# Stacked score products for two of four batches, one gate bias a batch, a third norm one step sooner, and filling products in the head

**Profiler page.** The page is one execution under the profiler, slowest core; times in us unless marked ns, Lnnn a source line. Parts: engine busy times, 40 slices in busy tenths (PEclk is TensorE's granted clock), DMA queues, the critical chain, the costliest instruction groups (busy, mean ns, idle before and its releaser), DMA issues.

```text
span 233.7 us, 4257 instructions
## 1 busy us (share of the span) xinstructions
PE 216.4 (93%) x1160; PEld 117.4 (50%) x1160; DVE 180.3 (77%) x466; ACT 155.0 (66%) x311; POOL 158.2 (68%) x211
## 2 busy tenths in 40 slices
PE   6759889999999989799999899999999999999983
PEld 2514566867787655344544344444444444444431
DVE  4567988977897756799885989976889876768771
ACT  2348476886786669576779676676666766776661
POOL 1678997998776417888653877666685665555561
PEclk9999999999998899999999999999999999999998
DMA  5896000000000257752055567045467063466301
GB/s 176 288 420 247 4 0 1 1 3 0 0 4 0 68 137 169 179 146 39 11 164 126 126 127 181 1 141 134 126 151 205 31 169 93 105 180 158 112 3 45
DMA packets 12361, 24.94 MB, mean 107 GB/s; under 512 B 1234, under 2 KB 2228, under 8 KB 12340
## 3 DMA queue, kind: packets, MB, share of 16 engines
q1 hardware_dynamic: 12340, 24.69, 38.1%
HBM read 23.38 MB, written 1.31 MB: 106 GB/s over the span
## 4 chain that ended last, share of the span: by engine, by line
PE 54%; POOL 11%; issue 5%; ACT 2%; DVE 1%; POOLq 0%; DVEq 0%
PE bank L486 15%; PE bank L487 15%; PE bank L488 15%; POOL side_lo L1626 7%; PE bank L596 2%; POOL w_lo L1517 2%; PE bank L556 1%; PE bank L609 1%; PE bank L627 1%; PE bank L728 1%; ACT prob_t L864 1%; PE bank L617 0%; PE bank L581 0%; PE bank L580 0%; POOL rstd L1482 0%
## 5 line engine op out<-in xcount | busy, mean ns | idle before, releaser
L1626 POOL TENSOR_TENSOR side_lo<-prob_t,side_hi 128x512 f16<-128x512 f32 x67 | 77.6, 1159 | 42.0 <-ACT side_hi L993 40.4
L1361 DVE SCALAR_TENSOR_TENSOR bank<-bank,fb,score 128x512 f32<-128x512 f32 x63 | 47.6, 755 | 13.7 <-PE bank L488 12.4
L993 ACT ACTIVATE side_hi<-prob_t 128x512 f16<-128x512 f32 x67 | 42.0, 628 | 24.0 <-DVE prob_t L1370 23.8
L985 ACT ACTIVATE score<-bank,fb 128x512 f32<-128x512 f32 x68 | 46.3, 681 | 14.6 <-PE bank L488 13.7
L486 PE MATMUL bank<-xt_hi,w_hi 128*128 128x512 f16 x136 | 51.6, 379 | 0.0
L487 PE MATMUL bank<-xt_lo,w_hi 128*128 128x512 f16 x136 | 51.5, 379 | 0.0
L488 PE MATMUL bank<-xt_hi,w_lo 128*128 128x512 f16 x136 | 51.5, 379 | 0.0
L1370 DVE TENSOR_TENSOR prob_t<-bank,cw_all 128x512 f32<-128x512 f32 x63 | 43.6, 692 | 6.5
L486 PE MATMUL bank<-side_hi,w_hi 128*128 128x512 f16 (+1 forms) x69 | 26.0, 377 | 3.7 <-POOL side_lo L1626 3.5
L488 PE MATMUL bank<-side_hi,w_lo 128*128 128x512 f16 (+1 forms) x69 | 25.9, 376 | 0.0
L487 PE MATMUL bank<-side_lo,w_hi 128*128 128x512 f16 (+1 forms) x69 | 25.9, 376 | 0.0
(11 more groups left out here) (165 smaller groups left out, 365.8 us busy)
## 6 DMA issues: line engine op xcount, KB each, us to landing
cw_all<-cw_scratch SPq DMA_DIRECT2D x24, 512.0 KB, 6.2
cw_all<-cw_scratch SPq DMA_DIRECT2D x8, 384.0 KB, 5.1
w_raw<-w_in SPq DMA_DIRECT2D x3, 960.0 KB, 10.0
x<-x_in SPq DMA_DIRECT2D x4, 256.0 KB, 8.2
cw_all<-cw_scratch SPq DMA_DIRECT2D x8, 128.0 KB, 2.8
fside<-fside_in SPq DMA_DIRECT2D x1, 768.0 KB, 9.3
y_out<-x SPq DMA_DIRECT2D x3, 256.0 KB, 6.5
att<-att_in SPq DMA_DIRECT2D x1, 512.0 KB, 5.0
```

Source lines behind the costliest of these rows:

```text
L985: nc.scalar.activation(silu[:, par, :], bank[2 * par][:, :], ACT.Silu, bias=cols(fb, FB_B1 + j, 1)).then_inc(silu_ready, 1)
L993: nc.scalar.activation(h_hi[:, (b + r) % HBUFS, :], h_v[:, (b + r) % 2, :], ACT.Copy).then_inc(h_hi_ready, 1)
L1361: nc.vector.scalar_tensor_tensor(h_u[:, :], h_u[:, :], cols(fb, FB_B3 + j, 1), silu[:, par, :], ALU.add, ALU.mult).then_inc(u_ready, 1)
L1626: nc.gpsimd.tensor_tensor(h_lo[:, at, :], h_v[:, (b + r) % 2, :], h_hi[:, at, :], ALU.subtract)\
```

**Old kernel.**

| | before |
|---|---|
| time, median of 3 | 234.95 us (233.33 to 235.33) |
| the profiled execution | 235.44 us, span 233.7 us |
| busy share of TensorE / VectorE / ScalarE / GpSimd | 93 / 77 / 66 / 68 % |
| scores of tile 8, 9, 12, 13, 14, 15 begin at | 46.94, 50.86, 63.39, 66.66, 70.20, 76.13 us |
| one score, query or expert product of 512 columns, as recorded | 0.38 us, the next one 0.21 us after |
| TensorE before the transposes of batch 1 (17.99 us) | idle 1.97 us, ended by ScalarE's normalisation |
| the chain that ended last, by engine | PE 54%, POOL 11%, issue 5%, ACT 2%, DVE 1% |

**Computes.**

```python
# x (4, 512, 128), context (4, 32, 128), 16 heads of 8 columns, 32 experts of 64, top 4
q, k, v = heads(layernorm(x) @ Wq.T + bq), heads(ctx @ Wk.T + bk), heads(ctx @ Wv.T + bv)
scores = einsum("bhqd,bhkd->bhqk", q, k) / sqrt(8)
scores = where(mask == 0, -1e9, scores) + fside          # (4, 16, 512, 32)
x = x + tanh(g_xattn) * (softmax(scores) @ v @ Wo.T + bo)
xf = layernorm(x)
p = softmax(xf @ gw + gb)        # 32 experts in 8 groups: best 4 groups, best 4 experts -> cw
y = sum_e cw[:, e] * ((silu(xf @ w1[e] + b1[e]) * (xf @ w3[e] + b3[e])) @ w2[e] + b2[e])
z = silu(xf @ sw1 + sb1) * (xf @ sw3 + sb3) @ sw2 + sb2
out = x + tanh(g_ffn) * (y + z)
```

**Modification.** For batches 2 and 3 the three score products are laid on top of each other: the high query half, the low half and the high half again are copied by small transfers into 96 rows (3 x 32) for each group of four heads, and the keys likewise (high, high, low), then spread over four heads by GpSimd. Four products of 96 rows and 128 columns a tile then stand for three of 128 rows and 512 columns. The query halves are kept for two batches only. VectorE no longer spreads the high keys of batches 2 and 3. The gate's bias enters the logits by one product a batch instead of four (for the norms that are `soon`). The norm of the third batch (n = 2) stands one step sooner, and so do GpSimd's low halves of queries 1 and 2; ScalarE scales query 1 ahead of that step's exponential. Eight filling products stand ahead of the transposes of batch 1.

```diff
+CROWS = HPC * HD
+STACK = 3 * CROWS
+STACKED_FROM = 2
...
-            for n, later in ((2, 3), (3, 2)):
+            for n, later in ((2, 2), (3, 2)):
...
+            def stack_keys():
+                sp.wait_ge(k_stack_cleared, 1)
+                sp.wait_ge(k_step, 3)
+                for s, part in enumerate((k_hi, k_hi, k_lo)):
+                    for g in range(CHUNKS):
+                        sp.dma_start(k_stack[s * CROWS:(s + 1) * CROWS, g, :],
+                                     part[g * CROWS:(g + 1) * CROWS, STACKED_FROM * KEYS:BATCHES * KEYS]).then_inc(k_stacked, 16)
+
+            def stack_queries(b):
+                sp.wait_ge(q_hi_ready, b + 1)
+                for s in (0, 2, 1):
+                    if s == 1:
+                        sp.wait_ge(q_lo_ready, b + 1)
+                    part = q_lo if s == 1 else q_hi
+                    for g in range(CHUNKS):
+                        sp.dma_start(q_stack[s * CROWS:(s + 1) * CROWS, b % 2, g, :],
+                                     part[g * CROWS:(g + 1) * CROWS, b % 2, :]).then_inc(q_stacked[b], 16)
+
+            stack_keys()
+            for b in range(STACKED_FROM, BATCHES):
+                stack_queries(b)
...
+                if soon(n):
+                    nc.tensor.matmul(product_bank(n)[:, 0:TE].rearrange("p (t e) -> p t e", t=TPB), bo_pick[:, :],
+                                     bo_rows[:, DIM:DIM + EXPERTS].unsqueeze(1).to_broadcast([2 * KEYS, TPB, EXPERTS]),
+                                     start=True, stop=True)
                 for t in range(TPB):
                     out = cols(product_bank(n), t, EXPERTS)
                     th, tl = cols(xt_hi, b * TPB + t), cols(xt_lo, b * TPB + t)
-                    if soon(n):
-                        nc.tensor.matmul(out, bo_pick[:, :], bo_rows[:, DIM:DIM + EXPERTS], start=True, stop=False)
-                    nc.tensor.matmul(out, th, gw_hi[:, :], start=not soon(n), stop=False)
-                    nc.tensor.matmul(out, th, gw_lo[:, :], start=False, stop=False)
-                    mm = nc.tensor.matmul(out, tl, gw_hi[:, :], start=False, stop=True)
+                    nc.tensor.matmul(out, th, gw_hi[:, :], start=not soon(n), stop=False, skip_group_check=soon(n))
+                    nc.tensor.matmul(out, th, gw_lo[:, :], start=False, stop=False, skip_group_check=soon(n))
+                    mm = nc.tensor.matmul(out, tl, gw_hi[:, :], start=False, stop=True, skip_group_check=soon(n))
...
-                if t.place == 0:
+                if t.place == 0 and t.batch < STACKED_FROM:
                     pe.wait_ge(q_hi_ready, t.batch + 1)
                     pe.wait_ge(q_lo_ready, t.batch + 1)
                     pe.wait_ge(kbd_hi_ready, t.batch + 1)
                     pe.wait_ge(kbd_lo_ready, t.batch + 1)
+                elif t.place == 0:
+                    pe.wait_ge(q_stacked[t.batch], 16 * 3 * CHUNKS)
+                    pe.wait_ge(kbd_stacked, t.batch - STACKED_FROM + 1)
...
-                nc.tensor.matmul(bank[t.par][:, :], ident16[:, :], cols(side_lo, t.place, HK), start=False, stop=False)
-                split_product(bank[t.par][:, :], cols(q_hi, t.n), cols(q_lo, t.n), cols(kbd_hi, t.batch, HK),
-                              cols(kbd_lo, t.batch, HK), start=False).then_inc(score_psum, 1)
+                nc.tensor.matmul(bank[t.par][:, :], ident16[:, :], cols(side_lo, t.place, HK), start=False,
+                                 stop=t.batch >= STACKED_FROM)
+                if t.batch < STACKED_FROM:
+                    split_product(bank[t.par][:, :], cols(q_hi[:, t.batch, :], t.place), cols(q_lo[:, t.batch, :], t.place),
+                                  cols(kbd_hi, t.batch, HK), cols(kbd_lo, t.batch, HK), start=False).then_inc(score_psum, 1)
+                    return
+                for g in range(CHUNKS):
+                    mm = nc.tensor.matmul(cols(bank[t.par], g), cols(q_stack[:, t.batch % 2, g, :], t.place),
+                                          kbd_stack[0:STACK, t.batch - STACKED_FROM, g, :], start=False, stop=True,
+                                          skip_group_check=True)
+                mm.then_inc(score_psum, 1)
...
+                    keep_warm(8, bank[2])
                     norm_transpose(1)
...
+                if n >= 2:
+                    act.wait_ge(score_psum, TPB * (n - 1))
+                nc.scalar.activation(q_hi[:, n % 2, :], qf[:, n % 2, :], ACT.Copy).then_inc(q_hi_ready, 1)
...
+                if (c, r) == (FIRST_C, 3):
+                    query_scale(1)
                 exps(Tile(c, r, 0))
                 if (c, r) == (FIRST_C, 2):
                     bounds(2, MASK_CUT, TILES * KEYS)
                     sides_hi(3)
-                if (c, r) == (FIRST_C, 3):
-                    query_scale(1)
...
+            nc.vector.tensor_reduce(own_head[:, :], a("head_of_row").rearrange("p (g h) -> p h g", g=CHUNKS), AXX, ALU.add)\
+                .then_inc(own_ready, 1)
...
-            KEYS_AT = {(FIRST_C, 3): 1, (0, 3): 2, (1, 3): 3}
+
+            SECOND_KEYS_AT = FIRST_C, 3
...
+            def keys_stack_apart(b):
+                if b == STACKED_FROM:
+                    pool.wait_ge(k_stacked, 16 * 3 * CHUNKS)
+                    pool.wait_ge(own_ready, 1)
+                at = b - STACKED_FROM
+                keys = k_stack[:, :, at * KEYS:(at + 1) * KEYS]
+                nc.gpsimd.tensor_tensor(
+                    kbd_stack[:, at, :, :].rearrange("p g (h k) -> p g h k", h=HPC),
+                    keys.unsqueeze(2).to_broadcast([P, CHUNKS, HPC, KEYS]),
+                    own_head[:, :].unsqueeze(1).unsqueeze(3).to_broadcast([P, CHUNKS, HPC, KEYS]), ALU.mult)\
+                    .then_inc(kbd_stacked, 1)
...
-            QUERY_LO_AT = {(0, 0): 1, (0, 3): 2, (1, 2): 3}
+            QUERY_LO_AT = {(-1, 3): 1, (0, 2): 2, (1, 2): 3}
...
-                    keys_lo_apart(KEYS_AT[c, r])
+                    (keys_lo_apart if KEYS_AT[c, r] < STACKED_FROM else keys_stack_apart)(KEYS_AT[c, r])
```

More of the change, by code:

```diff
@@ L103, in program @@
         k_hi, k_lo = sb("k_hi", [P, BATCHES * KEYS], F16), sb("k_lo", [P, BATCHES * KEYS], F16)
-        kbd_hi = sb("kbd_hi", [P, BATCHES * HK], F16)
-        kbd_lo = sb("kbd_lo", [P, BATCHES * HK], F16)
+        kbd_hi = sb("kbd_hi", [P, STACKED_FROM * HK], F16)
+        kbd_lo = sb("kbd_lo", [P, STACKED_FROM * HK], F16)
+        k_stack = sb("k_stack", [P, CHUNKS, (BATCHES - STACKED_FROM) * KEYS], F16)
+        kbd_stack = sb("kbd_stack", [P, BATCHES - STACKED_FROM, CHUNKS, P], F16)
+        q_stack = sb("q_stack", [STACK, 2, CHUNKS, SEQ], F16)
+        own_head = sb("own_head", [P, HPC], F32)
         v_rep = sb("v_rep", [P, BATCHES * DIM], F32)
@@ L122, in program @@
         qf = sb("qf", [P, 2, SEQ], F32)
-        q_hi, q_lo = sb("q_hi", [P, TOKENS], F16), sb("q_lo", [P, TOKENS], F16)
+        q_hi, q_lo = sb("q_hi", [P, 2, SEQ], F16), sb("q_lo", [P, 2, SEQ], F16)
         score = sb("score", [P, TPB, HK], F32)
@@ L196, in program @@
             sem("xn_ready"), sem("xt_psum"), sem("xt_hi_ready"), sem("xt_lo_ready"))
+        k_stack_cleared, k_stacked, own_ready, kbd_stacked = (
+            sem("k_stack_cleared"), sem("k_stacked"), sem("own_ready"), sem("kbd_stacked"))
+        q_stacked = [sem(f"q_stacked{b}") for b in range(BATCHES)]
         q_psum, qf_ready, q_hi_ready, q_lo_ready = (
@@ L826, in query_scale @@
                 act.wait_ge(qf_ready, n + 1)
-                nc.scalar.activation(cols(q_hi, n, SEQ), qf[:, n % 2, :], ACT.Copy).then_inc(q_hi_ready, 1)
+                if n >= 2:
+                    act.wait_ge(score_psum, TPB * (n - 1))
+                nc.scalar.activation(q_hi[:, n % 2, :], qf[:, n % 2, :], ACT.Copy).then_inc(q_hi_ready, 1)
             def bounds(step, lo, hi):
@@ L1150, in _ @@
             dve.wait_ge(q_hi_ready, 1)
-            nc.vector.tensor_tensor(cols(q_lo, 0, SEQ), qf[:, 0, :], cols(q_hi, 0, SEQ), ALU.subtract).then_inc(q_lo_ready, 1)
+            nc.vector.tensor_tensor(q_lo[:, 0, :], qf[:, 0, :], q_hi[:, 0, :], ALU.subtract).then_inc(q_lo_ready, 1)
             opens(MASK_CUT, TILES * KEYS)
@@ L1334, in step @@
                     values_apart(1, BATCHES - 1)
+                if (c, r) == SECOND_KEYS_AT:
+                    keys_apart(1)
                 if (c, r) == (LOOP_END, 1):
                     cw_low(0, 0, PAIRS_B)
-                if isinstance(c, int) and (c, r) in KEYS_AT:
-                    keys_apart(KEYS_AT[c, r])
                 if isinstance(c, int) and (c, r) == (LOOP_END, TPB - 2):
@@ L1465, in _ @@
             nc.gpsimd.memset(zeros[:, :], 0.0).then_inc(zeros_ready, 1)
+            nc.gpsimd.memset(k_stack[:, :, :], 0.0).then_inc(k_stack_cleared, 1)
             nc.gpsimd.memset(eps[:, :], EPS).then_inc(eps_ready, 1)
@@ L1490, in query_lo @@
                 pool.wait_ge(q_hi_ready, n + 1)
-                nc.gpsimd.tensor_tensor(cols(q_lo, n, SEQ), qf[:, n % 2, :], cols(q_hi, n, SEQ), ALU.subtract)\
```

(3 more changed lines are left out.)

**Predicted.** TensorE was taken to set the pace in attention's second half, with VectorE close behind. Savings of 1.8 + 0.7 + 0.3 + 0.4 = 3.2 us, counted at three quarters (2.4 us), gave 232.5 us, range 229.6 to 235.6.

**Effect.** New time over old: 1.0115, so slower.

The kernel with the change takes 237.88 us (median of 4, 236.52 to 240.25), the kernel before beside it 234.21 us (233.33 to 235.33): 1.0115 times, interval 1.0065 to 1.0165. It is slower by 1.2%, where 2.4 us less were forecast. All ratios in this document compare fast runs only (of these four runs the one of 240.25 us was slow), so they aren't the ratios of the medians. The profiled execution has a span of 235.2 us instead of 233.7.

What follows compares the result with a forecast made beforehand.

Steps and rivals of the forecast that it cites:

- the early norm was to remove a wait of 1.02 us in the head: Head: third norm one step sooner removes TensorE's 1.02 us wait for an exponential at 30.76 us.
- A gain of 0.4 us: Head's term in the sum: the 1.02 us wait taken away, 0.6 us given back by the query scale.
- The query scale ahead of tile 1's exponential: Head, ScalarE: the query scale, now ahead of tile 1's exponential, gives 0.6 us back.
- Short products paced by their weight loads, 0.2 us a tile, eight times: Score tiles of batches 2 and 3: four short products, each paced by a 0.10 us load, save 1.8 us over eight tiles.
- That VectorE was close: Attention's second half, 67 to 71 us: VectorE busy 3.85 of 4.00 us, so a shorter TensorE step soon meets it.
- a flat three quarters of the sum: Whole chain: of 3.2 us saved only three quarters, 2.4 us, counted because VectorE is so close.
- The last score tile at half clock, 0.3 us more: Last score tile: its block runs at half clock, so its products save some 0.3 us more, an estimate.
- One gate bias a batch, 0.7 us for two: Gate bias at 0.11 us a time: three fewer in each of two batches give 0.7 us.
- The transfers had 8 us and more before their first use: Stacked queries: 24 small transfers have some 8 us and more before first use, on a queue empty then.
- The filling products cost nothing: Head: eight filling products, 1.7 us, stand in TensorE's 1.97 us wait for the second batch's rows, so cost nothing.
- The strongest way to the other side: Short products bring the 75 to 77 us half clock sooner, some 10 us long: costs 5 us, about 237.5; slower 0.12.

**Why the prediction was wrong.**

The main cause of the measured loss is the order of two operations on ScalarE. With the third norm one step sooner, the normalisation of batch 2 stands ahead of the exponential of tile 1. ScalarE takes its operations in order, and so it waited 4.24 us for GpSimd's deviations while the scores of tile 1 lay ready. (The deviations' inputs were done at 22.03 us, but GpSimd was busy with other work until 25.65.) TensorE waited 5.18 us, and the scores of tile 3 began 5.32 us later than before; the granted clock fell to half inside this wait and stayed there until 34.05 us. With the exponential put first and nothing else changed, the kernel took 234.27 us instead of 237.88, 0.9999 of the kernel before. With the early norm alone put into the kernel before, it took 239.09 us, 1.0213 times, with a wait of 3.95 us. The Trainium skill says the same of ScalarE's order (TensorE: Matmul & The Clock Gate, section "Architectural detail: the array is 16× 32×32, not 1× 128×128"): ScalarE's and VectorE's queues are strict FIFO. The trace agrees: an exponential whose input was done at 25.63 us began at 30.18 us.

- **The step that failed: the early norm was to remove a wait of 1.02 us in the head.** The mechanism was seen (an exponential behind a normalisation that waits for its deviations), but only at its old place. It wasn't asked when the deviations would be ready at the new one. GpSimd had sums of bounds and low halves in its queue, and they were ready at 27.73 us; the exponential they now held up could have run at 25.6. The move took the wait from tile 2, where it cost 1.02 us, to tile 1, where it cost 5.18. A gain of 0.4 us was summed where 5.3 us were lost. Nor does the early norm pay with the exponential put first: the wait of 1.02 us is gone, but TensorE waits 1.33 us for the normalised rows of batch 2 and 1.05 us for an exponential in the step of tile 5, waits that no kernel with the norm at its old step has.
- **The query scale ahead of tile 1's exponential** was to cost 0.6 us. In the kernel after it added 1.2 us to the delay, for it too stood behind the normalisation (28.94 to 30.18 us). With the exponential put ahead of the normalisation the transposes of tile 1 wait 1.15 us, against 0.59 in the kernel before: close to 0.6.
- **Short products paced by their weight loads, 0.2 us a tile, eight times.** The size was wrong both ways. The products follow one another every 0.06 us, so a step that TensorE binds shrinks by 0.42 us (the steps of tiles 8 and 10). The Trainium skill puts back-to-back products of 128 columns at full clock at 55.6 ns from start to start (TensorE: Matmul & The Clock Gate, section "Wait — 56ns, not 53.3ns?"), with which the trace agrees (57 ns). The other steps up to tile 13 shrink by 0 to 0.08 us, because something else ends last there. In the kernel after TensorE waits 0.43 us for ScalarE in the step of tile 9 (no such wait before) and 0.40 us in that of tile 11 (0.27 before); in those of tiles 12 and 13 the profile lists no wait, but ScalarE is busy for all 3.20 us of the one and VectorE for 3.46 of 3.63 us of the other. So ScalarE is in the way too, and not only VectorE. That VectorE was close was said, but a flat three quarters of the sum is not what follows from it. Over tiles 8 to 13 stacking gives 1.0 us in the trace, and nothing in time that the runs can tell: two kernels that differ by it alone took 233.95 us without it and 234.27 us with it, each known to about 0.9 us.
- **The last score tile at half clock, 0.3 us more.** This term fell away: in the kernel after that tile began at 78.89 us at full clock.
- **One gate bias a batch, 0.7 us for two.** It gave more. The whole change shortens the step of tile 10 from 4.53 to 3.51 us, and stacking alone to 4.11, which leaves 0.6 us for one batch instead of 0.33. In the second batch the logits take from 71.56 to 72.63 us before (1.07 us), and 0.45 us with one bias product and no stacking (73.25 to 73.70): 0.6 again. The term was sized by the pitch ahead of a bias product alone (0.11 us); with the one behind it there are 0.23 us (71.73 to 71.96) for each, where now the next product follows in 0.03.
- **The transfers had 8 us and more before their first use.** In the kernel after they had 11.2 us (41.03 to 52.28). They need 8.8 us from the first issue to the last landing, and the last one landed some 2.5 us before tile 8 asked for it. With stacking alone and the norm at its old step they had 7.0 us, so tile 8 waited 1.84 us for them, and the kernel took 236.31 us, 1.0074 times. The early norm thus also gives the transfers their time, which the prediction did not see: each half of the change loses time by itself, and the two together lose time by ScalarE's order.
- **The filling products cost nothing**: right by the trace; no run leaves out these alone. They run from 16.04 to 17.93 us, TensorE still waits 0.24 us for the rows of batch 1, and tile 1 is late by 0.19 us where tile 0 was late by 0.18.
- **The strongest way to the other side** named the half clock, brought sooner by short products. It did not happen: with stacking alone the half clock began at 74.58 us, against 74.50 before. The half clock of the kernel after begins at 27.23 us, when TensorE had been idle for 1.57 us, so it can't be the cause of the wait.

**What to carry to other kernels.**

Before an operation is moved ahead in an engine's fixed order, look up when its last input is ready at the new place, on the engine that makes it, and what it would then stand in front of; an operation that waits holds up everything behind it, and here that turned a wait of 1 us into one of 5. Count small transfers by the time of their issues on one queue (12 in 7.5 us here), not by their bytes. A saving on the busiest engine is worth its full size only in the steps that this engine ends: go through them one by one and don't take a share of the sum.

**What the runs showed of the hardware.**

- Issuing one transfer of 32 KB between on-chip tiles occupied the issuing queue for 0.59 us, and its data landed 1.9 us after the start of the issue.
- The granted clock halved in every trace, at different places: for 3.4 us from 74.50 us before and from 74.58 with stacking alone, from 41.04 with the exponential first and from 40.10 with the same kernel unstacked, twice with the early norm alone (29.52 and 43.17) and with the norm put back (32.16 and 76.54), and for 6.8 us from 27.23 in the kernel after. Three of these stretches begin 0.2 to 0.4 us after TensorE has ended a wait of 1.05 us, and yet the kernel after has the same wait up to 44.59 us and keeps full clock. In the kernel before the profile lists no wait of TensorE in the 11 us ahead. So what sets it off stays open. In the kernel before the step of tile 14 took 5.93 us, of which 1.6 were at half clock; at full clock, and with one gate bias, the same step took 4.94 us in the kernel after.
- A product of 96 rows and 128 columns has a record of 218 ns and a pitch of 57 ns, one of 512 columns 379 ns and 215 ns.
